# A state-space mixer: one joined intra-chunk run per pair, C's projection moved into the last pair, and the first output's left side made in two steps

### What is the reference?

```python
proj = xn @ in_proj_w.T                      # gate, xBC, dt
xBC  = silu(causal_conv4(xBC) + conv_b)      # x (8192), B and C (8 groups x 128)
cum  = cumsum(softplus(dt + dt_bias) * A) within a chunk
y_intra = ((C B^T) * exp(cum_i - cum_j) * lower_triangle * dt_j) @ x
state   = carried from chunk to chunk, decayed by exp(cum_last)
y_inter = (C * exp(cum)) @ state
y = y_intra + y_inter + D * x
g = y * silu(gate)
g = g * rsqrt(mean(g*g over a group's 1024 channels) + eps) * norm_w
s = g @ out_w.T                              # 512 outputs
```

### What was edited?

Intra's two halves get a bank each (6 and 2) and run one after the other at the start of the next pair; turned x shares bank 3 with the states. The scores' products with the decays are two on DVE and two on POOL, where they were three and one. The next group's tile of C is projected inside the last pair, where a group that follows exists. The weight's high parts get a tile of their own (owh) for the first four channel tiles, and the output goes over the channel tiles in order 0 to 7. The left side of the first output chunk is split in two steps, channel tiles 0 to 6 and tile 7.

```diff
+        INTRA_BANK = (6, 2)
         def decayed_scores(g, p, a):                       # POOL, half 1; DVE has half 0
+            need(pool, decay, g, 4 * p + 3 + a)
+            did(pool.tensor_tensor(lm[:, 2 + a, :], lm[:, 2 + a, :], sc[:, sl(1)], ALU.mult), m_done_pool)
         def output(g, m, back):                            # PE
-            need(pe, g_lo, g, m + 1, back)
+            need(pe, g_lo, g, m + 2 if m else 1, back)
-                event, k = ((xdt_done, 2 * NP), (state_step, 13 * NP), (y_sum, 2 * NP), (y_done, 2 * NP))[m]
+                event, k = ((y_sum, 2 * NP), (state_step, 13 * NP), (y_sum, 2 * NP - 1), (y_done, 2 * NP))[m]
...
+                if m == 0 and p == NP - 1:
+                    need(pe, g_lo, g, 2, back)
         def group(g, first, last=False):                   # PE
-            project(g, 1, 0)
-            if not first:
+            if first:
+                project(g, 1, 0)
+                project(g, 1, 1)
+            else:
                 intra(g, NP - 1, 1, 1)
                 inter(g, NP - 1, 1, 1)
-            project(g, 1, 1)
-            if not first:
                 output(g, 0, 1)
...
             for p in range(NP):
                 if p:
+                    intra(g, p - 1, 0)
                     intra(g, p - 1, 1)
-                    inter(g, p - 1, 1)
+                    inter(g, p - 1, 0)
                 turn_x(g, p, 0)
                 project(g, 4 + 2 * p, 0)
+                if p:
+                    inter(g, p - 1, 1)
                 turn_x(g, p, 1)
+                project(g, 4 + 2 * p, 1)
                 states(g, p, 0)
-                project(g, 4 + 2 * p, 1)
+                project(g, 5 + 2 * p, 0)
                 states(g, p, 1)
-                intra(g, p, 0)
-                project(g, 5 + 2 * p, 0)
-                inter(g, p, 0)
                 project(g, 5 + 2 * p, 1)
+                if not more:
+                    intra(g, p, 0)
+                    inter(g, p, 0)
         def high_first(g, tiles, count):                   # ACT
+            need(act, gated, g, count)
+            need(act, out_made, g, 0)
+            did(act.copy(g_high(0)...[:, tiles, :], gT[:, tiles, chunk(0)]), g_hi)
         group, the end on ACT
-            for i in range(NP): ... square(g, NP - 1, 0); high_g(g, 0, 0) ... high_out(g, i)
+            high_first(g, slice(NP - 1, NP), 2 * NP - 1)
+            square(g, NP - 1, 0)
         def low_first(g, tiles, k):                        # DVE
+            need(dve, g_hi, g, k)
+            need(dve, squared, g, 2 * NP - 5 + 2 * k)
+            did(dve.tensor_tensor(gT_r[:, tiles, chunk(0)], gT[:, tiles, chunk(0)], g_high(0)...[:, tiles, :], ALU.subtract), g_lo)
         def group(g, first, last=False):                   # DVE
             if not first:
                 combine(g, NP - 1, 1, 1)                   # the pair 7, h = 1 of the group before
                 low_g(g, 1, 1)
...
             for p in range(NP):
+                if p:
+                    combine(g, p - 1, 0)
                 xdt_(g, p, 0)
                 if p:
+                    silu_gate(g, p, 1)
+                decayed_scores(g, p, 0)
+                if p:
                     combine(g, p - 1, 1)
-                decayed_scores(g, p, 0, 0)
                 xdt_(g, p, 1)
+                decayed_scores(g, p, 1)
                 carry(g, p, 0)
-                decayed_scores(g, p, 0, 1)
-                decayed_scores(g, p, 1, 0)
-                carry(g, p, 1)
                 convolve(g, 3 + p)
-                combine(g, p, 0)
+                carry(g, p, 1)
                 silu(g, 3 + p)
                 silu_gate(g, p + 1, 0)
-                silu_gate(g, p + 1, 1)
+                if not more:
+                    combine(g, p, 0)
-            for i in range(OW_POOL, NP): ... low_g(g, 0, 0) ... low_out(g, i)
+            low_first(g, slice(0, NP - 1), 1)
+            for p in range(OW_POOL, NP):
+                low_out(g, p)
+            low_first(g, slice(NP - 1, NP), 2)
```

More of the change, by code:

```diff
@@ L496, in mixer @@
         rs = sb("rs", [P, NC])
+        OW_OWN = 4
+        OW_POOL = 5
         oacc = sb("oacc", [P, NC, HID])
         gh = sb("gh", [P, NP * P], F32R)
-        OW_ORDER = (2, 3, 4, 5, 6, 7, 0, 1)
-        OW_POOL = 2
-        G_EARLY = 5
+        owh = sb("owh", [P, OW_OWN, HID], F32R)
         cpar_in, cpar_half = sem("cpar_in", 16, 16), sem("cpar_half", 1)
@@ L520, in mixer @@
         lag, decay, e_done = sem("lag", 4 * NP), sem("decay", 4 * NP), sem("e_done", 4 * NP)
-        m_done, m_done_pool = sem("m_done", 3 * NP), sem("m_done_pool", NP)
+        m_done, m_done_pool = sem("m_done", 2 * NP), sem("m_done_pool", 2 * NP)
         y_intra, y_inter = sem("y_intra", 2 * NP), sem("y_inter", 2 * NP)
@@ L525, in mixer @@
         var_made, var_out, rs_made = sem("var_made", 1), sem("var_out", 1), sem("rs_made", 1)
-        ow_hi, g_hi, g_lo = sem("ow_hi", NP), sem("g_hi", NC), sem("g_lo", NC)
+        ow_hi = sem("ow_hi", NP)
         ow_lo_pool, ow_lo_dve = sem("ow_lo_pool", OW_POOL), sem("ow_lo_dve", NP - OW_POOL)
+        g_hi, g_lo = sem("g_hi", NC + 1), sem("g_lo", NC + 1)
         out_made, out_added = sem("out_made", NC), sem("out_added", NC)
@@ L574, in ow_high @@
         def ow_high(p):
[L575 to L579, removed]
+            if p < OW_OWN:
+                return owh[:, p, :]
+            return zb_r[:, 0, sl(p % 2)] if p < 6 else xdl_r[:, sl(p % 2)]
         def ow_low(p):
@@ L684, in xdl_, with decayed_scores @@
                                        .broadcast_to([P, CH, 2, HP]), ALU.mult), xdl_done)
-            def decayed_scores(g, p):
-                need(pool, decay, g, 4 * p + 4)
-                did(pool.tensor_tensor(lm[:, 3, :], lm[:, 3, :], sc[:, sl(1)], ALU.mult), m_done_pool)
+            def decayed_scores(g, p, a):
+                need(pool, decay, g, 4 * p + 3 + a)
+                did(pool.tensor_tensor(lm[:, 2 + a, :], lm[:, 2 + a, :], sc[:, sl(1)], ALU.mult), m_done_pool)
             def gate(g, p, h, back=0):
@@ L706, in add_sq, with low_out @@
                 did(i, sq_added)
-            def low_out(g, i):
-                p = OW_ORDER[i]
-                need(pool, ow_hi, g, i + 1)
+            def low_out(g, p):
+                need(pool, ow_hi, g, p + 1)
                 did(pool.tensor_tensor(ow_low(p), ow[:, p, :], ow_high(p), ALU.subtract), ow_lo_pool)
@@ L734, in group @@
                     if p:
-                        gate(g, p - 1, 1)
+                        gate(g, p - 1, 0)
                     if 6 + 2 * p < tiles(last):
@@ L738, in group @@
                     xdl_(g, p, 1)
-                    decayed_scores(g, p)
+                    if p:
+                        gate(g, p - 1, 1)
+                    decayed_scores(g, p, 0)
                     if p:
                         add_sq(g, p - 1, 0)
+                    decayed_scores(g, p, 1)
+                    if p:
                         add_sq(g, p - 1, 1)
@@ L744, in group @@
                         low(g, 7 + 2 * p)
-                    gate(g, p, 0)
-                for i in range(OW_POOL):
-                    low_out(g, i)
+                    if 2 <= p < 2 + OW_OWN:
+                        low_out(g, p - 2)
+                low_out(g, OW_OWN)
+                gate(g, NP - 1, 0)
             group(0, True)
@@ L807, in output @@
                 i = 0
-                for n, p in enumerate(OW_ORDER):
-                    if m == 0 and n < OW_POOL:
-                        need(pe, ow_lo_pool, g, n + 1, back)
+                for p in range(NP):
+                    if m == 0 and p == NP - 1:
+                        need(pe, g_lo, g, 2, back)
+                    if m == 0 and p < OW_POOL:
+                        need(pe, ow_lo_pool, g, p + 1, back)
                     elif m == 0:
-                        need(pe, ow_lo_dve, g, n - OW_POOL + 1, back)
+                        need(pe, ow_lo_dve, g, p - OW_POOL + 1, back)
                     ghi = g_high(m)[:, p * P:(p + 1) * P]
@@ L835, in turn_x @@
                 need(pe, x_done, g, 3 + p)
-                if (p, h) == (0, 0):
-                    need(pe, s_out, g, 1)
+                if h:
+                    need(pe, xdt_done, g, 2 * p + 1)
+                elif p == 0:
+                    need(pe, s_out, g, 2)
                 else:
-                    need(pe, xdt_done, g, 2 * p + h)
+                    need(pe, state_step, g, 13 * p)
                 for c in range(CH):
-                    mm = pe.transpose(bank(2)[:, chunk(c)], xc[:, p % 2, chunk(h * CH + c)], ident[:, :])
+                    mm = pe.transpose(bank(3)[:, chunk(c)], xc[:, p % 2, chunk(h * CH + c)], ident[:, :])
                 did(mm, x_turned)
@@ L846, in states @@
                 need(pe, xdl_done, g, 2 * p + h + 1)
-                if (p, h) == (0, 0):
-                    need(pe, s_out, g, 2)
-                    need(pe, b_out, g, 2)
```

(93 more changed lines are left out.)

### What did one profiled run look like?

How to read it: one execution, slowest core, us unless ns; L and a number is a source line. 1 busy time by engine, 2 the same in 40 slices (tenths; PEclk the granted TensorE clock), 3 DMA queues, 4 the chain that set the end, 5 groups by cost and what they waited for, 6 DMA issues and landing times.

```text
span 1733.8 us, 28797 instructions
## 1 busy us (share of the span) xinstructions
PE 1683.3 (97%) x9960; PEld 1387.9 (80%) x9960; DVE 1398.2 (81%) x2307; ACT 1171.6 (68%) x2438; POOL 873.1 (50%) x650
## 2 busy tenths in 40 slices
PE   6899999999999999999999999999999999999978
PEld 6678878888788887888788887888878888788867
DVE  7779995799849997599966998489984999759984
ACT  3268872788638884488836887378854788358870
POOL 2236661467506663166623666057641667226663
PEclk9999999999999999999999999999999999999999
DMA  3333220423112221223113232133212222123213
GB/s 110 118 131 105 80 68 13 134 92 92 44 73 92 80 80 37 98 86 92 50 37 126 82 92 62 36 100 103 80 44 91 81 87 68 37 98 104 68 50 121
DMA packets 78623, 140.56 MB, mean 81 GB/s; under 512 B 18320, under 2 KB 20368, under 8 KB 77328
## 3 DMA queue, kind: packets, MB, share of 16 engines
q1 hardware_dynamic: 78480, 138.73, 24.9%
HBM read 132.41 MB, written 6.30 MB: 80 GB/s over the span
## 4 chain that ended last, share of the span: by engine, by line
PE 54%; POOL 20%; issue 13%; ACT 3%; DVE 2%; DMA 0%; POOLq 0%; SPq 0%; ACTq 0%; DVEq 0%
PE ps L785 23%; PE ps L815 19%; POOL gT L696 7%; POOL wl L675 4%; PE ps L867 3%; POOL xdl L681 3%; POOL sqa L705 3%; PE ps L878 3%; PE ps L854 3%; POOL lm L689 2%; PE ps L841 2%; ACT lm L969 1%; PE ps L794 1%; DVE ow_r L1198 1%; PE ps L825 1%
## 5 line engine op out<-in xcount | busy, mean ns | idle before, releaser
L785 PE MATMUL ps<-xnT_hi,wh 128*128 128x512 f32 x1144 | 473.6, 414 | 5.6 <-PEq L46 5.2
L785 PE MATMUL ps<-xnT_hi,wl 128*128 128x512 f32 x1144 | 450.5, 394 | 0.0
L785 PE MATMUL ps<-xnT_lo,wh 128*128 128x512 f32 x1144 | 448.1, 392 | 0.0
L969 ACT ACTIVATE lm<-cb,sTg 128x128 f32<-128x128 f32 x1024 | 325.0, 389 | 115.6 <-PE ps L815 115.6
L696 POOL TENSOR_TENSOR gT<-y,zb 128x512 f32<-128x512 f32 x128 | 244.0, 1906 | 208.9 <-DVE y L1192 208.8
L1111 DVE SCALAR_TENSOR_TENSOR acc<-ps,cpar,acc 128x1023 f32<-128x1023 f32 (+2 forms) x216 | 276.8, 1281 | 50.6 <-ACT acc L949 42.0
L681 POOL TENSOR_TENSOR xdl<-xdt,sTg 128x512 f32<-128x512 f32 x128 | 136.9, 1069 | 281.6 <-issue 205.9
L675 POOL TENSOR_TENSOR wl<-wraw,wh 128x512 fp32r<-128x512 f32 x141 | 182.6, 1295 | 158.9 <-ACT wh L942 158.7
L785 PEld LDWEIGHTS ps<-xnT_hi,wh 128*128 128x128 f32 x1144 | 216.2, 189 | 53.2 <-issue 15.8
L785 PEld LDWEIGHTS ps<-xnT_hi,wl 128*128 128x128 f32 x1144 | 215.6, 188 | 49.6
L785 PEld LDWEIGHTS ps<-xnT_lo,wh 128*128 128x128 f32 x1144 | 216.8, 190 | 39.1
(11 more groups left out here) (209 smaller groups left out, 3020.0 us busy)
## 6 DMA issues: line engine op xcount, KB each, us to landing
cb<-cum_rows SPq DMA_DIRECT2D x128, 512.0 KB, 3.8
wraw<-wt_in SPq DMA_DIRECT2D x144, 256.0 KB, 2.7
ow<-owt_in SPq DMA_DIRECT2D x8, 2048.0 KB, 7.8
xin<-x_in SPq DMA_DIRECT2D x8, 256.0 KB, 4.4
ffn_factor<-ff SPq DMA_DIRECT2D x8, 256.0 KB, 4.5
xc<-ffn_factor SPq DMA_DIRECT2D x8, 256.0 KB, 2.8
xc<-x_in SPq DMA_DIRECT2D x8, 256.0 KB, 3.0
out<-th SPq DMA_DIRECT2D x8, 256.0 KB, 2.0
```

The source lines that it names most:

```text
L785: mm = pe.matmul(bank(proj_bank(n, h)), wt[:, n % 3, k * P:(k + 1) * P], xt[:, k, sl(h)], start=i == 0, stop=i == 3 * KT - 1)
L969: i = act.activation(lm[:, 2 * h + a, chunk(c)], cb[:, a, chunk(cc)], ACT.Relu, bias=sT[:, 0, cc, 2 * p + a:2 * p + a + 1], scale=-1.0)
```

### How long did it take before?

| | before |
|---|---|
| time, median of 3 runs | 1731.27 us (1730.29 to 1733.58) |
| the profiled execution's own time | 1735.52 us |
| its span in the trace | 1733.8 us |
| mean granted TensorE clock | 0.988 |
| busy, share of the span | PE 97%, DVE 81%, ACT 68%, POOL 50% |
| chain that ended last | PE 54%, POOL 20%, issue 13%, ACT 3%, DVE 2% |

### Did it help?

Change in run time: +1.8%.

The changed kernel takes 1765.18 us (1763.58 to 1766.45, four runs) against 1732.42 us for the kernel before beside it: a ratio of 1.0185, interval 1.0163 to 1.0208. It is slower by 1.6 to 2.1%. The forecast was 1728 us, with a range up to 1745.

What follows compares the result with a forecast made beforehand. TensorE, busy for 97% of the span, was taken to bound the kernel. Cheaper switches (-15 us), seven group boundaries (+13 us) and the tail (-1 us) summed to -3 us, giving 1728 us, range 1708 to 1745.

Steps and rivals of the forecast that it cites:

- TensorE bounds the kernel: Whole kernel: TensorE is busy for 97% of the span and waits for nothing in the steady pair loop.
- the joined intra run is cheaper: Pair loop: states go straight into a projection, saving about 0.25 us a pair, 15 to 16 us over 64 pairs.
- the boundary term: Seven group boundaries: 3.5 to 4.5 us of waiting instead of about 1.9, +2 us each, +13 us in all.
- the slower clock behind the wait stays: Group boundaries: the slower clock that follows TensorE's wait was expected to remain, with no time added for it.
- 5.6 us, up to 6.5: Group boundary: counted chain from the end of inter(7,0) through gate, copy, square and low half to y_sum.
- VectorE's three low products: Group boundary: these products of the weights, if late, would stretch the counted chain from 5.6 to 6.5 us.
- VectorE gets looser in the pair loop: Pair loop: VectorE loses one product of scores per pair to GpSimd, which loosens but does not shorten the loop.
- the way to the slower side: Each pair: TensorE waits for decays, combine and carry, so 0.25 us is not won; 1744 us; slower overall had chance 0.32.
- the lost cover of C's projection: Group boundary: two projections of C move into the last pair, so about 5.5 us of cover is gone.
- the 1 us forecast for the tail: Tail after the last group: it had no cover before, so it was to gain about 1 us.

### Why was the prediction wrong?

The main cause: the first output product of a group (output 0) writes the accumulator bank that the change gave to intra's second half. That bank is released by an addition (y_sum), which VectorE has queued behind the low half of the product's last channel tile. So the split of the product's left side into seven tiles and one brings nothing: the seven tiles are ready at 667.2 us, and the product starts at 672.10, 0.1 us behind the end of the addition. TensorE waits 4.84 us at each of the seven group boundaries, where it waited 1.88. Moving only that addition ahead of the weights' low products took the kernel from 1765 to 1716 us; putting the product into another bank, with VectorE's order unchanged, gave 1722 us. With the addition early but the split made behind the first tile instead of the seventh, the kernel took 1752 us, so the 1716 us need both.

- That TensorE bounds the kernel, and that the joined intra run is cheaper, held. The forecast took 0.25 us a pair, 2 us a group, from the switch between states and intra; a pair without waits is 0.4 to 0.55 us shorter, and a group 2.6 us.
- The step that failed is the boundary term, "+2 us at seven boundaries, +13 us; the slower clock behind the wait stays". Its mechanism was right: it named the bank and the addition at the end of the chain. Its size was not. From the end of inter of pair 7's first half to the product it counted 5.6 us, up to 6.5; the trace has 8.05 (664.05 to 672.10). TensorE waited 5.88 us of it (1.04 ahead of the last intra and 4.84 ahead of the product), not 3.5 to 4.5. With 0.7 us for the slower clock, put at nothing, the term is +4.7 us a boundary, not +2.
- Two queues made the chain longer. The forecast let the gate of the last tile follow its input at once; GpSimd had a sum of squares and a low product of the weights in front, and began it 3.05 us later. VectorE's three low products, which it thought might come late, took 4.0 us and ended 0.3 us behind the square that follows the gate. The first took 1.74 us beside GpSimd's 2.11 us product, where one of the same size took 0.68 us in the kernel before while GpSimd stood idle. The Trainium skill's page "SBUF — State Buffer", section "Who interferes with whom", says that a VectorE instruction with two SBUF inputs contends with a GpSimd instruction that reads SBUF; the 1.74 against 0.68 us agree. The 1.04 us ahead of the last intra come from GpSimd too: its product of scores stands behind a sum of squares that comes late.
- The slower clock did not stay as it was: over 4.9 us from the product's start it was granted at 0.50 of 2.4 GHz after, 0.65 before and 1.00 with the early addition. The 48 matmuls there take 13.5, 12.8 and 11.6 us.
- The forecast said that VectorE gets looser in the pair loop, and gave waits of TensorE in each pair, for decays, combine and carry, as the way to the slower side. Waits came, but only in two of eight pairs (0.55 and 0.59 us, for the scaled x), and cost 1.1 us per group. They stay in the 1716 us variant, which is faster than the kernel before, so they are a smaller part of the loss.
- The forecast blamed the lost cover of C's projection. Net, that is about a third: one half of it put back gained nothing (1766.8 us), because GpSimd's queue, not TensorE, then set when the left side is ready. Both halves gave about 10 us (1755.6 us); the wait ahead of the product fell, but the second states run of the last pair, which the projection had covered, then waited 2.0 us in each group.

Per group this adds up: waits +5.1 us (7.02 instead of 1.88 from the first turn of x to output 0), cheaper runs -2.6 us, slower clock behind the wait +0.7 us; 3.2 us, against 3.4 us measured from one group's output 0 to the next's. The last group lost as much as the others (3.6 us), although the wait ahead of its product fell from 4.93 to 3.19 us: the 1 us forecast for the tail did not come, as the waits in the last pair rose from 4.3 to 7.5 us. Eight groups give some 27 us of the profiled 30.9; 2.9 us lie ahead of the first pair, where nothing was changed, and which the seven kernels reach between 106.1 and 109.0 us.

### What carries over to other kernels?

When an operand is split so that a product can start on the ready part, list every wait of the product's first instruction, the accumulator's release included; the slowest decides, and an in-order queue puts a cheap release behind whatever was queued ahead of it. Ask of each engine what stands in front of the releasing instruction, not only how long that instruction takes. Moving covering work away is to be judged by where the chain starts, and a chain that hangs on other engines' queues is not shortened by giving TensorE more to do.

### What did the runs show of the hardware that was not expected?

A wait's named releaser can be an earlier one: the profile gave gT_r, the low half of the left side, for the wait ahead of output 0 in three kernels, while output 0 started 0.10 us behind the end of y_sum in each of them (672.00 and 672.10 in the changed kernel, 670.94 and 671.04 with half of C's projection back, 653.93 and 654.03 with y_sum early). The hint was 0.75 us of "issue", time without a releaser, between gT_r and output 0 in the chain that ended last.

In the changed kernel VectorE worked strictly in its program's order: y_sum of the last half could have started once intra's 16 records were done, near 666.1 us, and started at 671.27, right behind the low half. The Trainium skill's page "PSUM — Partial Sum Buffer", section "Engine vs sequencer instructions", calls the queues of ScalarE, VectorE and GpSimd strict FIFO; this agrees.

A boundary wait can cost TensorE more than its length. Taking 4.14 us of wait away, by the early addition, shortened a group by 6.0 us, because the half-rate stretch behind it (matmuls at 0.43 us instead of 0.23 us) went too. Not every wait is followed by one. In the kernel before, the same wait of 1.88 us was followed by a granted clock of 1.00 over 4.9 us at the first boundary (250.86 us) and by 0.65 at the six others; with both halves of C's projection back, waits of up to 2.12 us at the boundaries were followed by 1.00. No run here separates why.
